# Sum stage with the next batch's first layer issued one group earlier; a third of the max stages' far masks moved to ScalarE; scan factors read by DMA

## The edit

In stage 0, `hidden` of the next batch is issued after the first group of the current batch, not after the second, in six of eight batches. In the max stages the far masks of 4 of 13 chunks (`far_by_scalar`) are made by ScalarE in two activations; VectorE makes the others. The row of pass factors of every batch was made by a broadcast on VectorE, a matmul and a copy on ScalarE; now TensorE transposes the whole table of factors once at the start, it is stored to DRAM, and each round of units loads its four rows with one broadcast DMA in bf16. The copy of the batch's keep factors (`keep_b`) is gone: `steps` reads `keep` itself. In the passage from stage 0 to 1, ScalarE's second near mask comes after the copy of the turned sums.

```diff
+def far_by_scalar(g):
+    return g % CHUNKS % 3 == 2
+def far_by_vector(g):
+    return sum(1 for i in range(g + 1) if not far_by_scalar(i))
...
+            def load_passes(J):
+                if J or ph == 2:
+                    sp.wait_ge(scanned, (J + turn) * U)
+                sp.dma_start(pass_in[:, :, :], pass_tab[J * K:J * K + U, :].unsqueeze(0).to_broadcast([D, U, P])).then_inc(pass_loaded, 16)
...
-                    if g == 1 and not last:
+                    if g == (1 if k in (K_FIRST, K_THIRD) else 0) and not last:
...
+                        if is_int(b, 0):
+                            pe.wait_ge(h_copied, B_NG)
                         hidden(J, k + 1, b + 1)
...
-                        pe.wait_ge(far_made, g + 1)
+                        pe.wait_ge(far_made, far_by_vector(g))
...
-            def row(n, q):
-                pe.wait_ge(pass_ready, n + 1)
-                nc.tensor.matmul(ps_chain[0:D, ROW], pass_bc[:, q, :], ident[:, :], start=True, stop=True).then_inc(row_ready, 1)
...
-                    row(n, u % 2)
...
+                by_far = sum(1 for i in range(g) if far_by_scalar(i))
                 nc.scalar.activation(to, low_in[:, g % LBUF, :, 0:n], ACT.Abs, bias=minus_low[:, 0:1]).then_inc(distance_ready, 1)
-                act.wait_ge(distance_ready, g + 1)
+                if far_by_scalar(g):
+                    far = a_sb[:, g % ABUF, 1, :, 0:n]
+                    nc.scalar.activation(far, low_in[:, g % LBUF, :, 0:n], ACT.Abs, bias=minus_far[:, 0:1]).then_inc(distance_ready, 1)
+                    act.wait_ge(distance_ready, g + by_far + 2)
+                    nc.scalar.activation(far, far, ACT.Relu, bias=one_col[:, 0:1], scale=-1.0)
+                else:
+                    act.wait_ge(distance_ready, g + by_far + 1)
                 nc.scalar.activation(to, to, ACT.Relu, bias=one_col[:, 0:1], scale=-1.0).then_inc(near_made, 1)
...
-            def copy_row(n):
-                act.wait_ge(row_ready, n + 1)
-                nc.scalar.activation(pass_row[:, :], ps_chain[0:D, ROW], ACT.Copy).then_inc(row_copied, 1)
...
             def tail():
                 if ph == 0:
                     near_mask(0)
-                    near_mask(1)
...
                 sums_turned(BNC - 1)
+                if ph == 0:
+                    near_mask(1)
...
-                    if cell == chunk_cells(g - ABUF)[-1] and g < 2 * BT * CHUNKS:
+                    if cell == chunk_cells(g - ABUF)[-1] and g < 2 * BT * CHUNKS and not far_by_scalar(g):
                         far_mask(g)
...
-                        v.scalar_tensor_tensor(ring[:, u, t, :], ring[:, u, t - 1, :], keep_b[:, u % 2, t:t + 1], ring[:, u, t, :],
+                        v.scalar_tensor_tensor(ring[:, u, t, :], ring[:, u, t - 1, :], keep[:, J * K + u, t:t + 1], ring[:, u, t, :],
...
-                v.tensor_tensor_scan(held[:, q, 1:P + 1], pass_row[:, :], ps_chain[0:D, LAST], held[:, q, 0:1],
+                v.tensor_tensor_scan(held[:, q, 1:P + 1], pass_in[:, u, :], ps_chain[0:D, LAST], held[:, q, 0:1],
...
-                    v.tensor_scalar(keep_b[:, q, :], tiles_of(keep, b), 0.0, None, ALU.add).then_inc(keep_copied, 1)
                     v.tensor_scalar(hot_head[:, q, :], iota1[:, :], head_rel[:, bass.ds(b, 1)], None, ALU.is_equal)
-                    v.tensor_scalar(pass_bc[:, q, :], ones[:, 0:D], passes[:, bass.ds(b, 1)], None, ALU.mult).then_inc(pass_ready, 1)
```

More of the change, by code:

```diff
@@ L915, in build_by_batch @@
     low_tab = nc.dram_tensor("b_low_tab", (NX, CELLS * P), BF16).ap()
+    pass_tab = nc.dram_tensor("b_pass_tab", (BNB, P), BF16).ap()
     xidx_tab = nc.dram_tensor("b_xidx_tab", (P, NX * XT), I32).ap()
@@ L929, in build_by_batch @@
     goes_on = sb("goes_on", [P, BNB])
-    keep_b = sb("keep_b", [P, 2, BG])
     iota1 = sb("iota1", [P, P])
@@ L935, in build_by_batch @@
     minus_low = sb("minus_low", [P, 1])
+    minus_far = sb("minus_far", [P, 1])
     one_col = sb("one_col", [P, 1])
@@ L940, in build_by_batch @@
     hot_head = sb("hot_head", [P, 2, P])
-    pass_bc = sb("pass_bc", [P, 2, D])
-    pass_row = sb("pass_row", [D, P])
+    pass_in = sb("pass_in", [D, U, P], BF16)
     held = sb("held", [D, 2, P + 1])
@@ L1003, in build_by_batch @@
         prefix = sb("prefix", [P, 1], F32, early)
+        pass_sb = sb("pass_sb", [BNB, P], BF16, early)
         ones_g = sb("ones_g", [P, BG], F32, early)
@@ L1080, in build_by_batch @@
     edges_stored, place_split = sem("b_edges_stored"), sem("b_place_split")
-    hot_ready, pass_ready, keep_copied, step_done, extracted = (sem("b_hot_ready"), sem("b_pass_ready"), sem("b_keep_copied"),
+    hot_ready, step_done, extracted = (sem("b_hot_ready"),
                                                                 sem("b_step_done"), sem("b_extracted"))
@@ L1085, in build_by_batch @@
     held_moved = sem("b_held_moved")
-    row_ready, row_copied = sem("b_row_ready"), sem("b_row_copied")
+    pass_made, pass_T, pass_copied, pass_stored, pass_loaded = (sem("b_pass_made"), sem("b_pass_T"), sem("b_pass_copied"),
+                                                                sem("b_pass_stored"), sem("b_pass_loaded"))
     head_ready, head_copied = sem("b_head_ready"), sem("b_head_copied")
@@ L1159, in sync_program @@
         sp.wait_ge(bounds_ready, 1)
+        sp.wait_ge(pass_copied, 1)
+        sp.dma_start(pass_tab[:, :], pass_sb[:, :]).then_inc(pass_stored, 16)
         for ph in range(3):
@@ L1267, in load_low @@
                     sp.wait_ge(near_made, g - LBUF + 1)
-                    sp.wait_ge(far_made, g - LBUF + 1)
+                    sp.wait_ge(far_made, far_by_vector(g - LBUF))
                 J, n, at = g // CHUNKS % BT, len(chunk_cells(g)) * P, chunk_cells(g)[0] * P
@@ L1305, in body_max @@
                     load_sums(J - 1)
+                if u == 0:
+                    load_passes(J)
                 for p in unit_chunks(u):
@@ L1368, in sync_program @@
                 sp.wait_ge(low_stored, 16 * NX)
+                sp.wait_ge(pass_stored, 16)
                 load_parts(0, len(M3_PARTS) - 2)
@@ L1597, in dense @@
                     mm.then_inc(cell_ready, 1)
-            def row(n, q):
-                pe.wait_ge(pass_ready, n + 1)
-                nc.tensor.matmul(ps_chain[0:D, ROW], pass_bc[:, q, :], ident[:, :], start=True, stop=True).then_inc(row_ready, 1)
             def extract(n, b, u):
                 pe.wait_ge(step_done, n * (BG - 1) + (BG - 1))
-                pe.wait_ge(row_copied, n + 1)
                 pe.transpose(ps_chain[0:D, LAST], ring[:, u, BG - 1, :], ident[:, :]).then_inc(last_T, 1)
@@ L1746, in tensor_program @@
                 weight(0, 1)
+                pe.wait_ge(pass_made, 1)
+                pe.transpose(ps_sum[0:BNB, 0:P], passes[:, :], ident[:, :]).then_inc(pass_T, 1)
+                pe.wait_ge(pass_copied, 1)
                 turns(pe, body_sums, tail)
@@ L1929, in body_max @@
                         near_masks(J, u, 2)
-                    copy_row(n)
                 elif later and ph == 2:
@@ L1964, in scalar_program @@
                     relu(0, g)
+                act.wait_ge(pass_T, 1)
+                nc.scalar.activation(pass_sb[:, :], ps_sum[0:BNB, 0:P], ACT.Copy).then_inc(pass_copied, 1)
                 turns(act, body_sums, tail)
@@ L2001, in vector_program @@
         v.tensor_scalar(minus_low[:, :], row_f[:, :], -1.0, -1.0, ALU.mult, ALU.add)
+        v.tensor_scalar(minus_far[:, :], row_f[:, :], -1.0, float(-P - 1), ALU.mult, ALU.add)
         v.tensor_copy(iota_b[:, :], iota1[:, 0:CELLS])
@@ L2014, in vector_program @@
                               ALU.subtract))
-        v.tensor_tensor(passes[:, :], whole[:, :], keep[:, :, 0], ALU.mult)
+        v.tensor_tensor(passes[:, :], whole[:, :], keep[:, :, 0], ALU.mult).then_inc(pass_made, 1)
         v.tensor_tensor(end_rel[:, :, :], rel[:, :, :], is_end[:, :, :], ALU.mult)
@@ L2292, in scan @@
                 dve.wait_ge(last_T, n + 1)
-                dve.wait_ge(row_copied, n + 1)
+                dve.wait_ge(pass_loaded, J * 16 + 16 * (turn + 1))
                 if u:
@@ L2383, in body_max @@
                 if u < U:
-                    dve.wait_ge(keep_copied, n + 1)
                     steps(J, u, n, 0)
@@ L2432, in tail @@
                     node_second(BNC - 1)
-                    far_mask(2)
                     cells(0, 0, 0, ph + 1)
```

## What the kernel has to compute

```python
h = jax.nn.relu(edge_attr @ W1.T + b1)            # 17 -> 96, per edge
w = h @ W2.T + b2                                 # 96 -> 96, per edge
agg = segment_sum(w * x[src], dst)                # stage 0
x = _layernorm(x + relu(x @ Ws.T + bs + agg @ Wn.T + bn))

def _sage_pool_layer(x, src, dst, Wp, bp, Ws, Wn, b, n_nodes):   # stages 1 and 2
    m = jax.nn.relu(x @ Wp + bp)
    agg = jax.ops.segment_max(m[src], dst, num_segments=n_nodes)
    return x @ Ws + agg @ Wn + b
```

## Where the time went without the edit

| | whole span | 600:1000 us (stage 0) | 2600:3100 us (stage 1) |
|---|---|---|---|
| TensorE matmul busy | 4398.3 us (90%) | 352.41 of 400 | 472.56 of 500 |
| VectorE busy | 3580.9 us (73%) | 217.87 | 434.53 |
| ScalarE busy | 1943.8 us (40%) | 70.98 | 291.59 |
| GpSimd busy | 3609.5 us (74%) | 297.75 | 392.98 |
| granted TensorE clock | 0.819 | 0.52 | 0.99 |

### Profiler output for the unedited kernel

How to read it: one execution, slowest core, us unless ns; L and a number is a source line. 1 busy time by engine, 2 the same in 40 slices (tenths; PEclk the granted TensorE clock), 3 DMA queues, 4 the chain that set the end, 5 groups by cost and what they waited for, 6 DMA issues and landing times.

```text
span 4894.2 us, 78582 instructions
## 1 busy us (share of the span) xinstructions
PE 4398.3 (90%) x24436; PEld 3373.3 (69%) x24436; DVE 3580.9 (73%) x8638; ACT 1943.8 (40%) x2320; POOL 3609.5 (74%) x3477
## 2 busy tenths in 40 slices
PE   6988898898899998889999999999799999999996
PEld 5877787787788887756666666666466666566664
DVE  5565655565656665578888888888588888888886
ACT  1122211121211211255556565655355555555552
POOL 7777777776777777277777777777377777777774
PEclk9965655555655565599999999999899999999998
DMA  4656665554556665655556555556455555555552
GB/s 89 66 85 69 82 73 72 76 83 66 77 69 80 84 81 83 107 129 121 134 123 135 127 127 122 137 128 153 122 118 123 125 130 119 124 122 130 120 127 67
DMA packets 602850, 514.92 MB, mean 105 GB/s; under 512 B 328689, under 2 KB 511666, under 8 KB 602018
## 3 DMA queue, kind: packets, MB, share of 16 engines
q1 hardware_dynamic: 491586, 340.56, 31.3%
q0 software_dynamic: 110944, 170.63, 24.8%
HBM read 449.97 MB, written 60.89 MB: 104 GB/s over the span
## 4 chain that ended last, share of the span: by engine, by line
POOL 47%; PE 30%; issue 16%; DVE 2%; ACT 2%; another core or an unknown queue 2%; DMA 1%; POOLq 0%; SPq 0%; ACTq 0%; DVEq 0%
POOL b_ring L1417 32%; POOL b_ring L1397 9%; PE b_ps L1497 9%; PE b_ps L1508 8%; POOL b_x_ring L1427 6%; PE b_ps L1594 4%; PE b_ps L1488 2%; PE b_ps L1522 1%; PE b_ps L1472 1%; PE b_ps L1611 1%; PE b_ps L1457 1%; ACT b_hT L1823 1%; PE b_ps L1512 1%; PE b_ps L1459 1%
## 5 line engine op out<-in xcount | busy, mean ns | idle before, releaser
L1417 POOL DMA_INDIRECT b_ring<-b_m_tab,b_src_idx x1568 | 1757.2, 1121 | 624.6 <-issue 562.1
L1594 PE MATMUL b_ps<-b_a_sb,b_m_sb 128*96 128x512 bf16 x8232 | 1904.1, 384 | 96.5 <-DVE b_acc L2273 89.4
L1397 POOL DMA_INDIRECT b_ring<-x_rows,b_src_idx x1563 | 1501.0, 960 | 498.3 <-issue 468.4
L1594 PEld LDWEIGHTS b_ps<-b_a_sb,b_m_sb 128*96 128x96 bf16 x8232 | 1003.7, 125 | 802.2 <-DVE b_acc L2273 117.9
L2273 DVE TENSOR_TENSOR b_acc<-b_ps,b_acc 96x512 f32<-96x512 f32 x1316 | 899.9, 684 | 233.9 <-PE b_ps L1594 182.4
L1497 PEld LDWEIGHTS b_ps<-b_w2a_sb,b_hT 97*128 97x128 f32 x3126 | 658.3, 307 | 373.8 <-issue 254.5
L1497 PE MATMUL b_ps<-b_w2a_sb,b_hT 97*128 97x96 f32 x3126 | 726.3, 403 | 200.0 <-ACT b_hT L1823 126.9
L1874 ACT ACTIVATE b_a_sb<-b_low_in,b_minus_low 128x2048 bf16<-128x2048 bf16 (+1 forms) x364 | 690.3, 1896 | 87.6 <-PE b_ps L1594 78.4
L1508 PE MATMUL b_ps<-b_ring,b_hot 128*128 128x96 f32 x3126 | 702.1, 396 | 3.1 <-issue 2.9
L1876 ACT ACTIVATE b_a_sb<-b_a_sb,b_one_col 128x2048 bf16<-128x2048 bf16 (+1 forms) x364 | 693.0, 1904 | 11.9
L1508 PEld LDWEIGHTS b_ps<-b_ring,b_hot 128*128 128x128 f32 x3126 | 661.4, 308 | 5.0 <-issue 4.8
(11 more groups left out here) (181 smaller groups left out, 3860.1 us busy)
## 6 DMA issues: line engine op xcount, KB each, us to landing
b_low_in<-b_low_tab SPq DMA_DIRECT2D x336, 512.0 KB
b_ea_sb<-b_ea SPq DMA_DIRECT2D x112, 256.0 KB
b_ring<-b_m_tab,b_src_idx POOLq DMA_INDIRECT x1568, 3.5
b_ring<-x_rows,b_src_idx POOLq DMA_INDIRECT x1563
b_agg<-b_agg_tab SPq DMA_DIRECT2D x42, 336.0 KB
b_m_tab<-b_m_out SPq DMA_DIRECT2D x28, 504.0 KB, 3.0
b_agg_tab<-b_rows_out SPq DMA_DIRECT2D x224, 48.0 KB
b_m_tab<-b_m_sb SPq DMA_DIRECT2D x28, 336.0 KB
```

The source lines that it names most:

```text
L1397: pool.indirect_dma_start(ring[:, s, t, :], None, x_rows, bass.IndirectOffsetOnAxis(src_idx[:, s, t:t + 1], 0)).then_inc(gathered0[s][t // ...
L1417: pool.indirect_dma_start(ring[:, u, t, :], None, m_tab[ph - 1], bass.IndirectOffsetOnAxis(src_idx[:, u, t:t + 1], 0)).then_inc(gathered1[ ...
L1594: mm = nc.tensor.matmul(ps_cell[cell_bank(cell)][0:D, :].rearrange("p (s n) -> p s n", s=ND), m3_sb[:, j, part3, :], a_sb[:, g % ABUF, h, ...
```

## On the chip

Slower: a run takes 3.1% more time than it did.

The changed kernel took 5030.3 us (5017.7 to 5042.9, four runs) beside 4874.0 us of the kernel before in the same comparison: a ratio of 1.031, 95% interval 1.023 to 1.039. It is slower. The forecast was 4765 us. The profiled execution has a span of 5034.5 us.

A forecast was written before the change was run, and what follows sets the result against it. It took GpSimd's gathers and TensorE as close chains in stage 0, and GpSimd as setting the pace in stages 1 and 2. Gains of 55 + 4 + 40, about 100 us, gave 4765 us, range 4705 to 4835.

The forecast's parts named there:

- Step 1: Stages 1 and 2: far masks on VectorE hold up gathers; moving 112 of 364 takes up to 80 us off their chain.
- some more: Stages 1 and 2: an unsized further gain for the gathers from the two small copies a unit, beyond the 80 us.
- Step 2: Stages 1 and 2: TensorE, 94% busy and waiting at times for ScalarE, follows only 40 us of the gathers' 80.
- Step 3: Stage 0: first layer one group earlier removes 95 us of TensorE's ReLU waits and frees held-back gathers; 55 us won.
- Step 4: Passage out of stage 0: moving the mask behind the copy wins 4 us.
- The way to the other side: ScalarE's four activations delay head copies 1.5 us beyond gains in 112 units, stage 0 gives 20 us: 4920 us; slower 0.06.

## Looking back

### Why the prediction was wrong

**The main cause of the loss.** A third of the far masks (112 of 364) went to ScalarE, which then runs four activations of 2 us in a row for such a chunk. It works through the program's fixed order, and in two units of every round the 0.23 us copy of the head rows stands behind these four. TensorE waited for this copy at the end of the unit, ahead of dense matmuls that don't need it: 2.80 and 1.99 us a round, 135.8 us in all, in two stages where TensorE was 94% busy before and had little slack to take it from. The whole change took 1.031 times the time of the kernel before. With the masks alone moved, the kernel before took 4.0% more (3.0 to 5.1%) and had the same wait, 135.9 us; with the masks back on VectorE and the rest of the change kept, the ratio was 0.999. With all of the moved work left on ScalarE and only TensorE's wait put ahead of the next transpose, which writes to the bank that the copy reads, the wait was gone and the ratio was 0.995. So the loss comes from a wait that stands too early for a copy behind four activations, and not from the amount of ScalarE's work.

**Step 1: gathers are held up by far masks on VectorE, 0.7 us each, 80 us in all.** This held, with a price somewhat above the 0.7 us. The 112 moved masks alone took the busy time of the gathers of stages 1 and 2 (both kinds) from 2107.1 to 2020.7 us, 86.4 us or 0.77 us a mask. With the rest of the change in both kernels it went from 2110.3 us to 2009.1 us in the changed kernel, 0.90 us a mask, and to 2026.3 us with the wait moved, 0.75 us a mask. One reading beside this step was wrong: the gap of 0.36 us between the gathers of the max stages spreads the one idle stretch of 84.8 us ahead of stage 1 over them all, and without it the gap is 0.30 us as in stage 0. The sum did not use it. The Trainium skill's page "GPSIMD Engine Reference" (Key points) says that GpSimd shares its SBUF interfaces with VectorE and contends with its instructions in a 2-port perf mode or with two SBUF inputs. The lengths of the gathers agree with this for the far mask, if the mask runs in such a mode, which no trace names. For the running max over two ring tiles they do not: the gather at 2621.73 us of the kernel before, beside such instructions, took 0.95 us, as long as an undisturbed one. The prediction's "some more" for the two small copies a unit was wrong: without them the mean gather took 1125 ns, with them 1121 ns.

**Step 2: TensorE follows half of that, a gain of 40 us in stages 1 and 2.** This step failed, and with it the sign. The prediction named the mechanism (small copies held behind four activations, TensorE waiting for them) but priced it, together with all else that TensorE might lack, at the 40 us that it took off the gathers' gain, without following one such copy through the timeline. This is the term that was mis-sized: the wait alone was 135.8 us. The timeline of the kernel before had the numbers for an estimate: the copy started 1.7 us after its matmul and took 0.23 us, the two activations of a moved mask put 3.8 us more in front of it, and TensorE's work behind that matmul ended 2.95 us after the matmul's start, which leaves about 2.8 us of waiting. Four terms on TensorE then come near the loss: the wait of 135.8 us, 30.3 us of longer dense matmuls (1904.1 to 1934.4 us busy) and 18.7 us more of waiting for a second small copy on ScalarE (`x_ring`, 4.1 to 22.8 us), less the row matmuls that are gone, 43.3 us busy before where the prediction had about 30. They make 141.5 us, and the two stages took 129.6 us longer.

Even without the wait the 40 us were too much. With the wait moved, stages 1 and 2 took 2789.0 us against 2808.1 us before, 19 us less, though the gathers' busy time was 80.8 us less. GpSimd was done with the gathers of stage 1 in 43 us less than before, but its idle time ahead of stage 2 grew from 62.5 to 118.7 us: the first gather of stage 2 waits until the rows made in stage 1 are stored, and stage 1 as a whole took 13 us more (stage 2 took 32 us less). TensorE, and no longer GpSimd, set the time there: of the chain that ended last, TensorE had 30% before and 63% with the wait moved, GpSimd 47% and 11%. So in stage 1 the shorter gathers became waiting.

**Step 3: the earlier first layer takes away the waits for the ReLU (95 us), and stage 0 gives 55 us.** The first half was right: alone, it took 113.9 us of these waits away. The second half failed. The last sum of stage 0 started at 2051 us instead of 2053 us, and the ratio was 0.997 (0.993 to 1.002). The time turned into other waits (26 us more for the multiplied rows, 28 us more that the profile puts down to no engine at two lines, some 27 us more at three further places) and 32 us more of matmul time. The prediction took a wait in front of an engine as time that this engine would win; here other waits filled it. It also counted on 27 us from gathers that are no longer held back: GpSimd waited for TensorE's sums as long as before (26.6 against 26.7 us), and the last gather started 11 us later. Why these waits grew by so much was not separated and stays open.

**Step 4: 4 us from the mask behind the copy in the passage.** Not seen. In the kernel before there was hardly a wait to take away: the transposes of the sums ended at 2062.13 us, and the copy started at 2062.17 us, as soon as the mask in front of it was done. The passage from the last sum to the first gather of stage 1 took 33 us before and 44 us after, and the 11 us lie in the load of the sums: TensorE waited 17.6 us for it, before 6.3 us. With the far masks back on VectorE and the rest kept, the passage was 36 us, with the masks alone moved 32 us. Why the load came later is open, and no run took this part alone.

**The way to the other side** that the prediction gave was a delay of 1.5 us, beyond what is won, in each of 112 units, with 20 us won in stage 0, and so 4920 us. It had the right mechanism and too little weight, 6% for slower. Its sum is wrong too: 4861.6 + 112 x 1.5 - 20 makes 5010 us, not 4920. That 5010 us lies near the measured time is partly luck, as the delay fell on 56 of the 112 units, at 2.4 us on average, and stage 0 gave nothing.

### What to carry to other kernels

Before work is moved to an idler engine, look in its timeline for the short operations that others wait for, and ask what the new work puts ahead of each of them; its busy share (40% here) does not tell that. When a matmul that a wait once guarded is removed, move the wait to the next instruction that needs it: here 2.75 and 4.05 us of other matmuls in between covered waits of 1.99 and 2.80 us. And a wait in front of an engine is a gain only if no other wait of the same stage fills it; when two engines run at nearly the same pace, count at most the distance to the second.

### What the runs showed of the hardware

A far mask of 0.71 us on VectorE (a comparison of bf16 with a column, 128x2048) cost the gathers 0.75 to 0.90 us, somewhat more than its own length, while the small float32 operations of 0.18 and 0.26 us (128x14 and 128x96) cost them nothing that shows. It is not the only operation that does this: in the kernel before, the gather at 2622.98 us, beside a float32 comparison of 1.09 us (128x896) and no far mask, took 1.41 us instead of 0.94.

The dense matmuls got longer as their waits grew: 384 ns each before, 389 in the changed kernel, 391 with the masks moved alone and 383 with the wait moved. The mean goes with the number of long ones: in the same order 149, 292, 353 and 115 of these matmuls took 600 ns or longer. Some of the long ones stand behind idle stretches. After 3.45 us of idle in the changed kernel six of them took 2.79 us, where the usual twelve take 2.75, so half the pace. The granted clock from 2643 to 2647 us was 0.57, near the lower level of 1.2 GHz, and 1.00 from 2634 to 2640 and from 2647 to 2652 us. The length of the idle stretch alone does not decide it, as two such stretches with the wait ahead of the transpose show:

```profile
2643.57 2.79 PE L1619 MATMUL b_ps<-b_a_sb,b_m_sb 128*96 128x512 bf16 x6 [3.45 <-DVE b_acc L2301]
```

```profile
2639.72 1.50 PE L1619 MATMUL b_ps<-b_a_sb,b_m_sb 128*96 128x512 bf16 x6 [3.46 <-DVE b_acc L2300]
...
2736.80 2.79 PE L1619 MATMUL b_ps<-b_a_sb,b_m_sb 128*96 128x512 bf16 x6 [3.46 <-DVE b_acc L2300]
```

The granted clock of stage 0 differed from run to run without moving its end: 0.97 between 200 and 600 us with the wait ahead of the transpose and 0.58 in the changed kernel, with the last sum at 2068 and 2053 us. The lengths of the matmuls there did not follow it either: in the kernel before, the median matmul of the second layer took 421 ns from 80 to 200 us, at a granted clock of 1.00, and 421 ns from 600 to 700 us, at 0.50. So the granted clock in the profile does not tell the pace of stage 0 in these traces.
